# Attention stage: V products taken two pairs of heads at a time and placed ahead of the next scores; output projection in the banks of the q, k, v products

## What was changed

V products no longer run in each step for the pair before it. In an even step they run for the two pairs before it, as the last thing of the step, so that the scores of the next step follow; an odd step has none. The four heads' results fill the 512 columns of the bank, and one ScalarE and one VectorE instruction of 128x512 take them out where two of 128x256 each did. The second fill of a step now comes ahead of the V products. The two halves of the output projection, still in steps 2 and 3, go to the two chunk banks in place of `tr`; ScalarE takes them out at the start of the next step. The last two sequences keep pieces of the old order.

```diff
-LAST_NEAR = NB - 2, 5
+LAST_NEAR = NB - 2, 6
 def values_at(t, s, odd):
     if (t, s) <= LAST_NEAR:
-        return [pair_at(t, s, 1, odd)]
+        return [pair_at(t, s, 2, odd), pair_at(t, s, 1, odd)] if s % 2 == 0 else []
...
+        def proj_bank(b, n):
+
+            return chunk_bank[n] if b < NB - 2 else tr
...
         def values_bank(b, q):
 
-            return chunk_bank[1] if (b, q) >= (NB - 2, PAIRS - 2) and q % 2 == 0 else o_bank
+            if alone(b, q):
+                return (o_bank if q % 2 else chunk_bank[1])[:, 0:T]
+            return o_bank[:, q % 2 * T:(q % 2 + 1) * T]
...
-                    wait(pe, o_lo, PAIRS, b, q - 1 if (b, q) >= (NB - 2, PAIRS - 2) else q)
+                    wait(pe, o_lo, PAIRS, b, q - 1 if alone(b, q) else q - q % 2)
...
-                def project(t, b, n, its):
+                def project(b, n, its):
                     wait(pe, o_lo, PAIRS, b, PAIRS)
+                    if b < NB - 2:
+                        wait(pe, chunk_out, 12, b + 2, 7 + n)
...
+                    if j in (8, 9):
+                        wait(pe, out_proj, TT, b - 2, j - 7)
...
-                        c, name, n = fill_at(t, 2 * s)
-                        if name == "proj" and live(c) and not closing(t):
-                            project(t, c, n, 1 - odd)
+                        if not closing(t):
+                            if s in PROJ_PAIRS and live(t - 1):
+                                project(t - 1, PROJ_PAIRS.index(s), 1 - odd)
+                            fill(t, 2 * s + 1)
                         for b, q, its in values_at(t, s, odd):
                             if live(b):
                                 values(b, q, its)
...
-                        for b, q, its in taken_at(t, s, odd):
+                        if not closing(t) and not closing(t - 1):
+                            if s - 1 in PROJ_PAIRS and live(t - 1):
+                                projected(t - 1, PROJ_PAIRS.index(s - 1))
+                            empty(*fill_at(t, 2 * s - 1), 1 - odd)
+                        for b, q, its, n in taken_at(t, s, odd):
                             if live(b):
-                                wait(act, pv_done, PAIRS, b, q + 1)
+                                wait(act, pv_done, PAIRS, b, q + n)
...
-                                nc.scalar.activation(o_h[:, o_at(q, its), :], values_bank(b, q)[:, 0:T], ACT.Copy).then_inc(o_hi, 1)
-                        empty(*fill_at(t, 2 * s - 1), 1 - odd)
+                                nc.scalar.activation(o_part(o_h, q, its, n), result_of(b, q, n), ACT.Copy).then_inc(o_hi, n)
...
-                                nc.vector.tensor_tensor(o_l[:, o_at(q, its), :], values_bank(b, q)[:, 0:T], o_h[:, o_at(q, its), :].bitcast(F32), ALU.subtract).then_inc(o_lo, 1)
+                                nc.vector.tensor_tensor(o_part(o_l, q, its, n), result_of(b, q, n), o_part(o_h, q, its, n).bitcast(F32), ALU.subtract).then_inc(o_lo, n)
```

More of the change, by code:

```diff
@@ L852, in _ @@
                 steps(step)
-TR_FILLS = [("x2", 0, 1), ("h", 0, 2), ("gates", 0, 3), ("proj", 0, 4), ("qk", 0, 5), ("proj", 1, 6)] + [("qk", j, 6 + j) for j in range(1, 8)]
+TR_FILLS = [("x2", 0, 1), ("h", 0, 2), ("gates", 0, 3), ("qk", 0, 5)] + [("qk", j, 6 + j) for j in range(1, 8)]
+PROJ_PAIRS = 2, 3
 QK_ORDER = [1, 0, 2, 3, 4, 6, 5, 7]
@@ L863 @@
 LOW_PLACE = [(3,1),(4,1),(5,1),(5,1),(6,1),(6,1),(7,1),(7,1)]
-TR_LAG = {"h": 2, "proj": -1, "x2": -2, "gates": -2, "qk": 1}
-TR_PER = {"h": 1, "proj": TT, "x2": 1, "gates": 1, "qk": 8}
+TR_LAG = {"h": 2, "x2": -2, "gates": -2, "qk": 1}
+TR_PER = {"h": 1, "x2": 1, "gates": 1, "qk": 8}
 PAIRS = H // 2
@@ L905, in taken_at @@
     if t == NB:
-        return [(t - 1, q, 1 - odd) for q in {0: (PAIRS - 3, PAIRS - 2), 2: (PAIRS - 1,)}.get(s, ())]
+        return [(t - 1, q, 1 - odd, 1) for q in {0: (PAIRS - 3, PAIRS - 2), 2: (PAIRS - 1,)}.get(s, ())]
     before = (t, s - 1) if s > 0 else (t - 1, PAIRS - 1)
-    return [(b, q, odd if b == t else 1 - odd) for b, q, _ in values_at(*before, 0)]
+    made = values_at(*before, 0)
+    return [(b, q, odd if b == t else 1 - odd, len(made)) for b, q, _ in made[0:1]]
 def chunks_at(t, s):
@@ L982, in o_at, with alone, result_of, o_part @@
             return q + 2 * its if q < 2 else q + 2
+        def alone(b, q):
+            return (b, q) >= (NB - 2, PAIRS - 2)
         def values_bank(b, q):
-            return chunk_bank[1] if (b, q) >= (NB - 2, PAIRS - 2) and q % 2 == 0 else o_bank
+            if alone(b, q):
+                return (o_bank if q % 2 else chunk_bank[1])[:, 0:T]
+            return o_bank[:, q % 2 * T:(q % 2 + 1) * T]
+        def result_of(b, q, n):
+            return values_bank(b, q) if n == 1 else o_bank[:, :]
+        def o_part(o, q, its, n):
+            return o[:, o_at(q, its):o_at(q, its) + n, :].rearrange("p k t -> p (k t)")
         def wait_x2(eng, b):
@@ L1004, in raw_block @@
             return raw[:, QK_ORDER[j], :].rearrange("p (m n) -> p m n", m=4)
-        drained = {"h": out_h, "proj": out_proj, "x2": out_x2, "gates": out_gates, "qk": out_qk}
+        drained = {"h": out_h, "x2": out_x2, "gates": out_gates, "qk": out_qk}
         def tr_free(eng, t, name, j):
@@ L1109, in values @@
                             h = 2 * q + side
-                            last = nc.tensor.matmul(values_bank(b, q)[side * HD:(side + 1) * HD, 0:T], v[its][:, m, h * HD:(h + 1) * HD],
+                            last = nc.tensor.matmul(values_bank(b, q)[side * HD:(side + 1) * HD, :], v[its][:, m, h * HD:(h + 1) * HD],
                                                     pT[q % 2 * 2 + side][:, m, :], start=(m == 0), stop=(m == TT - 1))
                     last.then_inc(pv_done, 1)
-                def project(t, b, n, its):
+                def project(b, n, its):
                     wait(pe, o_lo, PAIRS, b, PAIRS)
+                    if b < NB - 2:
+                        wait(pe, chunk_out, 12, b + 2, 7 + n)
+                    else:
+                        wait(pe, out_gates, 1, b - 1, 1)
+                        wait(pe, out_proj, TT, b, n)
                     if first(b):
                         pe.wait_ge(wo_lo, FIRST_LO + 4)
-                    tr_free(pe, t, "proj", n)
-                    product(nc, tr[:, 0:D], lambda k: (o_h[:, o_at(k, its), n * P:(n + 1) * P], o_l[:, o_at(k, its), n * P:(n + 1) * P]),
+                    product(nc, proj_bank(b, n)[:, 0:D], lambda k: (o_h[:, o_at(k, its), n * P:(n + 1) * P], o_l[:, o_at(k, its), n * P:(n + 1) * P]),
                             lambda k: (wo_h[:, k, :], wo_l[:, k, :]), range(HW // P)).then_inc(tr_proj, 1)
@@ L1147, in fill @@
                     b, name, j = fill_at(t, i)
-                    if name in (None, "proj") or not live(b) or name == "h" and first(b):
+                    if name is None or not live(b) or name == "h" and first(b):
                         return
@@ L1213, in step @@
                                 values(b, q, its)
-                        if name == "proj" and closing(t):
-                            project(t, c, n, 1 - odd)
+                        if closing(t) and s in PROJ_PAIRS:
+                            project(t - 1, PROJ_PAIRS.index(s), 1 - odd)
                         if closing(t) and s >= 4:
@@ L1218, in step @@
                                 project_last(k, odd)
-                        fill(t, 2 * s + 1)
+                        if closing(t):
+                            fill(t, 2 * s + 1)
                 steps(step)
@@ L1255, in empty @@
                                              bias=cols[:, g + 1:g + 2], scale=cols[:, g:g + 1]).then_inc(out_qk, 1)
[L1256 to L1259, removed]
                     if name == "x2":
@@ L1265, in empty, with projected @@
                         nc.scalar.activation(logit[:, bass.ds(b * TT, TT), :], fill_bank(b)[:, 0:TT * E].rearrange("p (n e) -> p n e", n=TT), ACT.Copy).then_inc(out_gates, 1)
+                def projected(b, n):
+                    wait(act, tr_proj, TT, b, n + 1)
+                    wait(act, tr_gates, 1, b - 1, 1)
+                    nc.scalar.activation(proj[:, n, :], proj_bank(b, n)[:, 0:D], ACT.Copy).then_inc(out_proj, 1)
                 def chunk(b, j, odd):
@@ L1289, in step @@
                     for s in range(PAIRS):
-                        for b, q, its in taken_at(t, s, odd):
+                        if not closing(t) and not closing(t - 1):
[3 more added lines that the diff above has]
+                        for b, q, its, n in taken_at(t, s, odd):
                             if live(b):
-                                wait(act, pv_done, PAIRS, b, q + 1)
+                                wait(act, pv_done, PAIRS, b, q + n)
                                 if q in (0, 2):
                                     wait(act, tr_proj, TT, b - (2 if q == 0 else 1), TT)
```

(18 more changed lines are left out.)

## What the kernel has to compute

```python
qkv = (h @ Wqkv.T).reshape(b, n, 3, H, HD)              # H = 16 heads, HD = 64
q = _ln(qkv[:, :, 0].transpose(0, 2, 1, 3), qn_g, qn_b)
k = _ln(qkv[:, :, 1].transpose(0, 2, 1, 3), kn_g, kn_b)
v = qkv[:, :, 2].transpose(0, 2, 1, 3)
scores = jnp.einsum('bhnd,bhmd->bhnm', q, k) / jnp.sqrt(jnp.float32(HD))
attn = jax.nn.softmax(scores, axis=-1)
o = jnp.einsum('bhnm,bhmd->bhnd', attn, v)              # the V products
o = o.transpose(0, 2, 1, 3).reshape(b, n, H * HD)
x = x + o @ Wout.T                                      # the output projection
```

## Baseline

| | before |
|---|---|
| time, median of 3 runs | 1450.46 us (1447.7 to 1451.57) |
| span of the profiled execution | 1449.0 us |
| PE busy | 1391.5 us (96%) |
| PE weight load busy | 1175.2 us (81%) |
| ACT busy | 1041.2 us (72%) |
| DVE busy | 968.6 us (67%) |
| POOL busy | 913.1 us (63%) |
| V products (128x64 weights, 128x256 results) | x1024, 139.6 us busy |
| scores, the first of three terms | x512, 85.8 us busy |

### Profiler output for the unedited kernel

One profiled execution on the slowest core, in us unless ns is written; L12 is line 12 of the kernel. 1 busy time (PEld: TensorE's weight loads), 2 busy tenths in 40 slices (PEclk: granted clock), 3 DMA queues, 4 the chain that ended last, 5 costly groups with the idle time before them and its releaser, 6 DMA issues. The chain is left out here.

```text
span 1449.0 us, 30428 instructions
## 1 busy us (share of the span) xinstructions
PE 1391.5 (96%) x10795; PEld 1175.2 (81%) x10795; DVE 968.6 (67%) x2250; ACT 1041.2 (72%) x2762; POOL 913.1 (63%) x855
## 2 busy tenths in 40 slices
PE   7899999997899999999999999999999989999997
PEld 6899999995677877787787778777787778889896
DVE  6877776645666676576667667667656568678763
ACT  5566666556898789888888888888988742466662
POOL 2676667643668767867776876876777620364633
PEclk9899999999999999999999999999999999999999
DMA  5432222110100100110110110011011127145522
GB/s 157 130 109 67 73 67 74 48 30 30 37 9 30 52 34 19 53 45 9 52 45 17 44 52 23 31 52 45 9 45 38 37 99 296 37 107 152 140 34 29
DMA packets 61638, 89.04 MB, mean 61 GB/s; under 512 B 6144, under 2 KB 50992, under 8 KB 58800
## 3 DMA queue, kind: packets, MB, share of 16 engines
q1 hardware_dynamic: 53232, 75.82, 16.1%
q0 software_dynamic: 6144, 8.39, 3.5%
q10 hardware_dynamic: 2112, 2.88, 0.6%
HBM read 61.90 MB, written 25.18 MB: 60 GB/s over the span
## 5 line engine op out<-in xcount | busy, mean ns | idle before, releaser
L1349 POOL TENSOR_TENSOR prob<-prob,share_p 128x512 f32<-128x512 f32 x256 | 271.8, 1069 | 214.3 <-DVE share_p L1456 214.3
L1450 DVE TENSOR_REDUCE shift<-bank 128x2 f32<-128x512 f32 x256 | 164.7, 684 | 235.2 <-PE bank L1083 235.2
L1230 ACT ACTIVATE prob<-bank,shift 128x256 f32<-128x256 f32 x512 | 236.8, 485 | 77.7 <-DVE shift L1450 77.6
L147 PE MATMUL bank<-wqkv_h,rowsT_h 128*128 128x512 f32 x384 | 159.5, 415 | 2.8 <-PEq L311 1.7
L147 PE MATMUL bank<-wqkv_h,rowsT_l 128*128 128x512 f32 x384 | 151.1, 394 | 0.0
L147 PE MATMUL bank<-wqkv_l,rowsT_h 128*128 128x512 f32 x384 | 151.0, 393 | 0.0
L1110 PE MATMUL bank<-pT,landing 128*64 128x256 f32 x1024 | 139.6, 394 | 4.4 <-ACT pT L1306 4.4
L1095 PE MATMUL bank<-ident,prob 128*128 128x128 f32 x1024 | 140.3, 280 | 0.5 <-POOL prob L1349 0.5
L1337 POOL TENSOR_TENSOR landing<-landing,rq 128x512 f32<-128x512 f32 x128 | 132.0, 1053 | 8.4 <-DVE rq L1404 8.4
L1095 PEld LDWEIGHTS bank<-ident,prob 128*128 128x128 f32 x1024 | 109.5, 141 | 18.6 <-POOL prob L1349 1.0
L1230 ACT ACTIVATION_READ_ACCUMULATOR prob<-bank,shift 128x1 f32 x512 | 110.9, 217 | 0.0
(11 more groups left out here) (324 smaller groups left out, 4557.4 us busy)
## 6 DMA issues: line engine op xcount, KB each, us to landing
landing<-in_fc1s SPq DMA_DIRECT2D x6, 1024.0 KB, 4.8
landing<-in_fc2s SPq DMA_DIRECT2D x6, 1024.0 KB, 4.8
rows<-in_x SPq DMA_DIRECT2D x16, 256.0 KB, 3.0
xT<-in_xT SPq DMA_DIRECT2D x16, 256.0 KB, 2.7
x_again<-in_x SPq DMA_DIRECT2D x16, 256.0 KB, 2.7
x_rows<-x SPq DMA_DIRECT2D x16, 256.0 KB, 3.2
rows<-x_rows SPq DMA_DIRECT2D x16, 256.0 KB, 3.1
x<-x_rows SPq DMA_DIRECT2D x16, 256.0 KB, 2.8
```

What stands on the lines that cost most here:

```text
L147: last = nc.tensor.matmul(out, a, b, start=(n == 0), stop=(n == 3 * len(ks) - 1))
L1230: last = nc.scalar.activation(prob[at][:, n, :], score_bank[side][:, n * T:(n + 1) * T], ACT.Exp, bias=shift[:, at, n:n + 1], scale=-1.0, ...
L1349: nc.gpsimd.tensor_tensor(prob[at][:, :, :], prob[at][:, :, :], share[:, at, :].unsqueeze(2).to_broadcast([P, TT, T]), ALU.mult).then_inc( ...
L1450: nc.vector.tensor_reduce(shift[:, s % 2 * 2 + side, :], score_bank[side][:, :].rearrange("p (n m) -> p n m", n=TT), AX, ALU.min).then_inc ...
```

## Expected

The prediction took TensorE to bound the attention stage. Fewer changes of shape were to win 18 us and a late division to cost 4, so 14 us less: 1436 us, range 1424 to 1447 us.

## On the chip

Change in run time: +0.98%.

The changed kernel took 1464.82 us (median of 4 runs, 1463.18 to 1467.08) beside 1450.68 us for the kernel before: ratio 1.0098, 95% interval 1.0084 to 1.0112, so slower by 14 us. The span of the profiled execution grew from 1449.0 to 1462.3 us.

The account below looks back on a forecast made before the run.

Parts of the forecast that it names:

- TensorE bounds the stage at full clock: Attention stage, 400 to 1050 us: TensorE busy all 650 us at full granted clock, ACT with 561.57 us of work.
- The gain of fewer changes of shape: TensorE's order: changes of weight shape fall from 31 to 20 a pass at 0.11 us each, 18 us in all.
- The step that failed: Attention stage: TensorE doesn't wait for ACT, DVE or bank `tr`, so relieving them adds nothing to the sum.
- The wait for the division of pair 7: Transposes of pair 7 wait for its second division, as step 7 gets shorter: 0.3 us a pass, 4 us in all.
- The named way to a slower kernel: In uneven steps ACT and POOL come late: 0.5 us in four steps a pass, 30 us lost, about 1462 us.
- the projection's new banks: Output projection in the chunk banks: relieves bank `tr`, which TensorE doesn't wait for, so nothing gained.

## Looking back

### Why the prediction was wrong

The main cause of the slowdown is a wait for `tr`, the PSUM bank into which TensorE puts its fills, groups of four transposes of q or k. The change put the second fill of a step ahead of the V products. In steps 4 to 6 the first fill's result is then still in `tr`, because ScalarE takes it out only after the exponentials, one copy of transposed probabilities and one or two high parts (copies of blocks of q and k). The trace after shows 31.9 us of such waits in 46 places, 0.32, 0.83 and 0.79 us in steps 4, 5 and 6. With ScalarE's eviction put ahead of the high parts, and nothing else changed, the waits fell to 3.8 us and the kernel took 1433.05 us, 32 us less than the 1464.82 us of the change and 19 us less than the kernel before.

- **That TensorE bounds the stage at full clock, and that the change pays only if no new wait opens, was right.** The granted clock stayed 1.00 from 400 to 1050 us, and idle time went from 0 to 24.6 us of 650.
- **The gain of fewer changes of shape was right in its mechanism, and sized too small.** I counted 11 changes between groups of different weight shapes fewer in a pass at 0.11 us, 1.2 us, less 0.3 us for a late division, so 0.9 us a pass. The kernel with ScalarE's eviction put first has passes of 51.10 us against 52.12, 1.02 us less; over 16 passes that is 16.3 us of the 17.1 us by which its span was shorter (1431.9 against 1449.0). That this is so near to 0.9 is partly luck: three small waits are left in that pass, 0.28, 0.19 and 0.16 us by the distances of starts, so the order itself gave about 1.65 us, 0.15 us a change. With V products one pair at a time, the fill moved ahead of them (one change fewer) made steps 0, 2 and 3 shorter by 0.15, 0.14 and 0.14 us. The price of 0.11 us came from a fill between V products and scores; what a change costs the V products was not in it. Taking the V products in twos with the fill behind them made steps 2 and 3 together 12.50 us long instead of 12.80, and with the fill ahead as well 12.34. That groups of other shapes cost time between them agrees with the Trainium skill, TensorEngine Tiling (Array Packing), Key Properties: changing the tiling mode drains TensorE. No run here changes the shapes alone, so the drain itself is not shown.
- **The step that failed was to say that bank `tr` is something TensorE doesn't wait for, and so to put nothing in the sum for the fill's new place.** In the trace before, a V group of 1.02 us always stood between chunk and second fill. The prediction treated the new place as a matter of shapes only, and asked neither when ScalarE takes out the first fill nor what had covered that time. The timeline before has the answer, for step 5:

```profile
710.47 0.39 PE L147 MATMUL bank<-wqkv_h,rowsT_l 128*128 128x512 f32 x1
710.79 1.08 PE L1110 MATMUL bank<-pT,landing 128*64 128x256 f32 x8
711.80 0.66 PE L1170 MATMUL bank<-ident,landing 128*128 128x128 f32 x4
```

```profile
710.70 0.80 ACT L1254 ACTIVATE landing<-bank,cols 128x512 f32<-128x512 f32 x1
```

The eviction ended at 711.50 us and the next fill began at 711.80, a slack of 0.3 us. Without the V products between them the fill could have followed the chunks at 710.70 (710.47 + 0.23), 0.8 us before the bank was let go. The loss in step 5 came out at 1.00 us by the starts (714.75 to 715.98, less 0.23), of which 0.14 us lie between the eviction's end and the fill's start. The V products behind the fill stand too, though what they read is ready: the Trainium skill, PSUM — Partial Sum Buffer, Engine vs sequencer instructions, states that matmuls start in program order, and the trace agrees, with the V products of step 4 starting 0.56 us after a fill that had waited 0.32, and more than 1 us after the last copy that they need (705.59 + 0.61 = 706.20).

- **The wait for the division of pair 7 was real, and smaller.** I put it at 0.3 us a pass; the transposes of pair 7 to the next chunk take 1.00 us against 0.84, so 0.16 us.
- **The named way to a slower kernel had the right time by luck, for its cause is another.** It gave 1462 us from scores waiting for exponentials and transposes waiting for divisions in uneven steps, by 0.5 us in four steps of each pass. The idle time listed for them is 3.1 and 1.3 us in the whole run, and by the starts only the 0.16 us of pair 7 is there in a pass. With V products in every step, so steps about as even as before, but the fill still ahead of them, the kernel took 1474.34 us, slower still.
- **That the projection's new banks bring nothing by themselves was right.** With them alone the kernel took 1451.39 us beside 1451.76 us.

### What to carry to other kernels

Before work is moved from between two uses of a buffer, ask what that work covered: an engine that shows no wait has slack only in the order it has now, and the slack is read from when the other engine lets the buffer go. A wait opened in this way is removed where the releasing engine stands, by letting it release the buffer before it does work that nobody needs yet; here one swapped line turned a loss of 14 us into a gain of 19 us. No run has the swapped line in the kernel before; there TensorE had no idle time from 400 to 1050 us that it could have removed. When a change has two parts, four kernels (each part in or out) tell them apart.

### What the runs showed of the hardware

A wait shows smaller in the idle column than it costs. In step 5 of the changed kernel the profile gives 0.83 us of idle time before the second fill, while the starts are 1.23 us apart where 0.23 is usual, so 1.00 us is lost, because the last matmul's modelled end lies 0.39 us after its start. Over a pass the idle times of 0.32, 0.83 and 0.79 us (1.94 in all) are 0.47, 1.00 and 0.94 us by the starts (2.41 in all). Removing them by putting ScalarE's eviction first shortened the pass by 53.28 - 51.10 = 2.18 us and not by 2.41, since step 6 then has a new small wait of 0.28 us: its first fill starts 1.21 us after the transposes of probabilities where 0.93 is usual, just behind ScalarE's eviction of the fill before (754.36 + 0.83 = 755.19):

```profile
754.12 1.09 PE L1115 MATMUL bank<-ident,prob 128*128 128x128 f32 x8
755.33 0.63 PE L1196 MATMUL bank<-ident,landing 128*128 128x128 f32 x4
```

```profile
754.36 0.83 ACT L1282 ACTIVATE landing<-bank,cols 128x512 f32<-128x512 f32 x1
```

The view of waits lists nothing there: the transposes' modelled end (754.12 + 1.09 = 755.21) leaves only 0.12 us before the fill. Distances between starts show such a wait in full.

A fill that waits for the bank starts 0.14 us after the end of ScalarE's eviction: 715.84 to 715.98 in step 5 and 741.87 to 742.01 in step 1 of the changed kernel, and 755.19 to 755.33 above.
